# A selective scan with experts: softplus, gate, GpSimd's order, the B and C transfers, and one quarter in four

## What was changed

Softplus becomes relu(v) + ln(1 + exp(-|v|)): ScalarE does relu, abs, exp and ln for two channel tiles at a time, within the bank pj, and VectorE adds; before, VectorE copied, cut and took the maximum. ScalarE makes the first decay out of delta alone. The gate goes to VectorE, just behind the skip term, which now writes ysum. GpSimd makes edge ahead of u, and adds it to u only after a quarter; the quarter of a step comes one step later. B and C come in separate transfers, B freed by u, C by the product. In every fourth step there is no quarter: the half goes to a buffer of its own, and TensorE adds its two parts.

```diff
-DELTA_AT = (9, 10)
-Z_AT = (11, 12)
-SOFTPLUS_AT = 12
-DX_AT = 13
+DELTA_AT = (8, 10)
+SOFTPLUS_AT = (9, 12)
+DX_AT = (10, 13)
+FIRST_AT = 14
+Z_AT = (13, 14)
...
+        last_half = sb("last_half", [P, SQ * T // 2])
...
+        def quarters(g, kk):
+
+            return 3 * (GS // NQ) * g + kk // NQ * 3 + kk % NQ - FOLD_FROM // NQ * 3
...
+            def rows_of(par, h, q):
+
+                return bc_d[par:par + 1, S * h + SQ * q:S * h + SQ * q + SQ, :].rearrange("o s t -> o (s t)"
+                                                                                         ).broadcast_to([P, SQ * T])
+
+            def load_b(J, par, q):
+
+                used, stored = STEPS * (J - 1) + STEPS - NQ + q + 1, 16 * (J + 1)
+                if not isinstance(J, int):
+                    used, stored = sp.snap(sp.lower_val(used)), sp.snap(sp.lower_val(stored))
+                sp.wait_ge(bc_stored, stored)
+                if not (isinstance(J, int) and J == 0):
+
+                    sp.wait_ge(u_done, used)
+                    if isinstance(J, int) and J == 1:
+                        sp.wait_ge(own_u, len([i for i in range(STEPS - NQ + q + 1) if shared_u(0, i)]))
+                nc.sync.dma_start(bc[:, 0, SQ * q:SQ * q + SQ, :].rearrange("p s t -> p (s t)"), rows_of(par, 0, q)
+                                  ).then_inc(b_in[q], 16)
+
+            def load_c(J, par, q):
 
                 mixed, stored = STEPS * (J - 1) + STEPS - NQ + q + 1, 16 * (J + 1)
                 if not isinstance(J, int):
...
                 if not (isinstance(J, int) and J == 0):
 
                     sp.wait_ge(mul_done, mixed)
-                rows = bc_d[par:par + 1].rearrange("o (h s) t -> o h (s t)", h=2)
-                nc.sync.dma_start(bc[:, :, SQ * q:SQ * q + SQ, :].rearrange("p h s t -> p h (s t)"),
-                                  rows[:, :, SQ * q * T:SQ * (q + 1) * T].broadcast_to([P, 2, SQ * T])
-                                  ).then_inc(bc_in[q], 16)
...
+                    if k == BC_AT + 1 and not (last and ci == 1):
+                        store_bc(J + 1, 1 - ci)
+                    if k == 0 and not (first and ci == 0):
+                        load_c(J, ci, NQ - 1)
+                    if k >= STEPS - NQ and not (last and ci == 1):
+                        load_b(J + 1, 1 - ci, k - (STEPS - NQ))
+                    if k > STEPS - NQ and not (last and ci == 1):
+                        load_c(J + 1, 1 - ci, k - 1 - (STEPS - NQ))
                     if k == Z_AT[1] + 1 and not last:
                         sp.wait_ge(pj_full, pj_index(J, PJ_Z + 1) + 1)
                         load_xnT(J + 2)
-                    if k == BC_AT + 1 and not (last and ci == 1):
-                        store_bc(J + 1, 1 - ci)
-                    if k > STEPS - NQ and not (last and ci == 1):
-                        load_bc(J + 1, 1 - ci, k - 1 - (STEPS - NQ))
-                    if k == 0 and not (first and ci == 0):
-                        load_bc(J, ci, NQ - 1)
...
                 J, c, q = 2 * g + ci, k // NQ, k % NQ
                 K = GS * g + kk
-                if k == 0:
-                    pool.wait_ge(dx_ready, J + 1)
-                if c == 0:
-                    pool.wait_ge(bc_in[q], 16 * (J + 1))
-                wait(pool, scan_done, K - 1)
                 at_zero = isinstance(J, int) and J == 0
-                ins = nc.gpsimd.tensor_tensor(
-                    u[:, kk % 2, 0:states * T].rearrange("p (s t) -> p s t", s=states),
-                    dx[:, ci, c, :].unsqueeze(1).broadcast_to([P, states, T]),
-                    bc[:, 0, SQ * q:SQ * q + states, :], ALU.mult)
-                if at_zero:
-                    ins.then_inc(u_done, 1)
-                    return
-                ins.then_inc(u_main, 1)
-                if q == 0:
+                if q == 0 and not at_zero:
 
                     if c == 0:
                         pool.wait_ge(first_ready, J)
                     pool.wait_ge(carry_saved, STEPS * (J - 1) + NQ * c + NQ)
                     nc.gpsimd.tensor_tensor(edge[:, c, :], a_first[:, c, :], carry[:, c, :], ALU.mult
                                             ).then_inc(edge_ready, 1)
-                    pool.wait_ge(edge_ready, CT * (J - 1) + c + 1)
-                pool.wait_ge(u_main, K - STEPS + 1)
-                if states < SQ:
+                if q == 0 and c % 2 == 0:
+                    pool.wait_ge(dx_ready, 2 * J + c // 2 + 1)
+                if c == 0:
+                    pool.wait_ge(b_in[q], 16 * (J + 1))
+                wait(pool, scan_done, K - 1)
+                ins = nc.gpsimd.tensor_tensor(
+                    u[:, kk % 2, 0:states * T].rearrange("p (s t) -> p s t", s=states),
+                    dx[:, ci, c, :].unsqueeze(1).broadcast_to([P, states, T]),
+                    bc[:, 0, SQ * q:SQ * q + states, :], ALU.mult)
+                ins.then_inc(u_done if at_zero else u_main, 1)
+
+            def add_edge(g, kk):
+
+                ci, k = kk // STEPS, kk % STEPS
+                J, c, q = 2 * g + ci, k // NQ, k % NQ
+                if isinstance(J, int) and J == 0:
+                    return
+                if shared_u(g, kk):
                     pool.wait_ge(own_u, len([i for i in range(kk + 1) if shared_u(g, i)]))
+                pool.wait_ge(edge_ready, CT * (J - 1) + c + 1)
+                pool.wait_ge(u_main, GS * g + kk - STEPS + 1)
                 heads = u[:, kk % 2, :].rearrange("p (s t) -> p s t", s=SQ)[:, :, 0]
                 nc.gpsimd.tensor_tensor(heads, heads, edge[:, c, SQ * q:SQ * q + SQ], ALU.add).then_inc(u_done, 1)
 
...
 
                 K = GS * g + kk
                 pool.wait_ge(mul_done, K + 1)
-                wait(pool, quarter_done, K - 1 - FOLD_FROM)
-                nc.gpsimd.tensor_tensor(half[:, kk % 2, :], prod[:, kk % 2, 0:SQ * T // 2],
+                if kk % NQ == NQ - 1:
+                    pool.wait_ge(sum_done, K - 3)
+                    dst = last_half[:]
+                else:
+                    wait(pool, quarter_done, quarters(g, kk - 1))
+                    dst = half[:, kk % 2, :]
+                nc.gpsimd.tensor_tensor(dst, prod[:, kk % 2, 0:SQ * T // 2],
                                         prod[:, kk % 2, SQ * T // 2:SQ * T], ALU.add).then_inc(half_done, 1)
 
             def quarter(g, kk):
 
+                if kk % NQ == NQ - 1:
+                    return
                 K = GS * g + kk
                 pool.wait_ge(half_done, K - FOLD_FROM + 1)
                 pool.wait_ge(sum_done, K - 7)
                 nc.gpsimd.tensor_tensor(quart[:, kk % 8, :], half[:, kk % 2, 0:T], half[:, kk % 2, T:2 * T],
                                         ALU.add).then_inc(quarter_done, 1)
 
-            def gate(g, ci, c):
-
-                J = 2 * g + ci
-                if c == 0:
-                    pool.wait_ge(z_ready, J + 1)
-                pool.wait_ge(y_skip, CT * J + c + 1)
-                nc.gpsimd.tensor_tensor(gz[:, ci % 2, c, :], xin[:, ci % 2, c, :], gz[:, ci % 2, c, :],
-                                        ALU.mult).then_inc(gated, 1)
-
             def body(g, first=False, last=False):
                 for kk in range(GS):
-                    before = (g, kk - 1) if kk > 0 else (g - 1, GS - 1)
-                    folded = not ((last and kk > 0) or (first and kk - 1 < FOLD_FROM))
+                    ahead = (g, kk + 1) if kk < GS - 1 else (g + 1, 0)
                     if not (last and kk == GS - 1):
-                        make_u(g if kk < GS - 1 else g + 1, (kk + 1) % GS)
-                    if folded:
-                        halve(*before)
-                        quarter(*before)
-                    if not (first or last) and kk % 4 == 0:
-                        gate(g, (kk - 8) // STEPS, ((kk - 1) // 4 - 1) % CT)
-                    if last and kk == 0:
-                        gate(g, -1, CT - 2)
-                    if (first or last) and kk % 4 == 1 and not (first and kk in (1, GS - 3)):
-                        gate(g, (kk - 5) // STEPS, (kk // 4 - 1) % CT)
+                        make_u(*ahead)
+                    if not ((last and kk > 1) or (first and kk - 2 < FOLD_FROM)):
+                        quarter(*((g, kk - 2) if kk > 1 else (g - 1, GS + kk - 2)))
+                    if not (last and kk == GS - 1):
+                        add_edge(*ahead)
+                    if not ((last and kk > 0) or (first and kk - 1 < FOLD_FROM)):
+                        halve(*((g, kk - 1) if kk > 0 else (g - 1, GS - 1)))
...
-            def first_decay(J):
-
-                act.wait_ge(first_arg, J)
+            def first_decay(J, par):
+
+                act.wait_ge(pj_free, pj_ahead(J, PJ_DT + 1) + 1)
                 wait(act, edge_ready, CT * (J - 1))
-                nc.scalar.activation(a_first[:], a_first[:], ACT.Exp).then_inc(first_ready, 1)
+                for c in range(CT):
```

(162 more changed lines are left out.)

## The program it belongs to

```python
def mamba(xn):                               # x_in: silu of a causal convolution of 4 taps, (1, 4096, 512)
    delta = jax.nn.softplus(einsum(delta_in, dt_proj_w) + dt_proj_b)
    A = -jnp.exp(A_log)                      # (512, 16)
    def step(h, inp):
        dA = jnp.exp(dt[:, :, None] * A[None])   # dt, bt, ct, xt: delta, B, C, x_in of one row
        h = dA * h + dt[:, :, None] * bt[:, None, :] * xt[:, :, None]
        y = jnp.einsum('bds,bs->bd', h, ct) + D * xt
        return (h, y)
    return jnp.einsum('ble,de->bld', y * _silu(z), out_proj_w)

xn = _layernorm(x)                           # x: (1, 4096, 256)
out = x + mamba(xn) + moe(xn)                # moe: top 2 of 8 experts, 256 -> 1024 (gelu) -> 256
```

## Where the time went without the edit

| | |
|---|---|
| median of 3 runs | 1516.08 us (1510.91 to 1518.23) |
| the profiled execution | 1512.13 us, span 1510.3 us |
| VectorE (DVE) busy | 1259.7 us, 83% |
| GpSimd (POOL) busy | 1240.5 us, 82% |
| TensorE (PE) busy | 1180.2 us, 78% |
| ScalarE (ACT) busy | 954.5 us, 63% |
| chain that ended last | POOL 40%, PE 23%, DVE 14%, issue 11%, DMA 6%, ACT 2% |

### Profiler output for the unedited kernel

How to read it: one execution, slowest core, us unless ns; L and a number is a source line. 1 busy time by engine, 2 the same in 40 slices (tenths; PEclk the granted TensorE clock), 3 DMA queues, 4 the chain that set the end, 5 groups by cost and what they waited for, 6 DMA issues and landing times.

```text
span 1510.3 us, 22959 instructions
## 1 busy us (share of the span) xinstructions
PE 1180.2 (78%) x6118; PEld 998.0 (66%) x6119; DVE 1259.7 (83%) x1398; ACT 954.5 (63%) x1737; POOL 1240.5 (82%) x1160
## 2 busy tenths in 40 slices
PE   5776466387997989797988979797989979656555
PEld 2664354376886878786877868777878868545343
DVE  5487975689888888789988888888898888798996
ACT  1532442477877787877877777777878777543421
POOL 3135776799998989899998999799998999876795
PEclk9986877699999999999998999898999999788776
DMA  9752511834545363635345363636355453523532
GB/s 316 269 203 91 181 56 60 321 108 151 172 134 185 110 213 93 221 109 190 122 149 188 120 189 104 206 122 195 120 150 170 134 178 117 184 85 120 158 112 76
DMA packets 104530, 233.41 MB, mean 155 GB/s; under 512 B 13921, under 2 KB 61537, under 8 KB 102113
## 3 DMA queue, kind: packets, MB, share of 16 engines
q1 hardware_dynamic: 92976, 211.37, 42.8%
q0 software_dynamic: 6144, 16.79, 3.5%
q10 hardware_dynamic: 5296, 3.79, 0.9%
HBM read 190.75 MB, written 41.16 MB: 154 GB/s over the span
## 4 chain that ended last, share of the span: by engine, by line
POOL 40%; PE 23%; DVE 14%; issue 11%; DMA 6%; ACT 2%; ACTq 1%; POOLq 1%; SPq 1%; DVEq 0%
POOL u L501 21%; POOL half L528 10%; DVE hs L986 6%; PE m L1181 5%; PE pj L1116 4%; DMA bc<-bc_d 4%; PE m L1194 4%; PE ysum L1152 4%; POOL quart L536 3%; PE pj L1133 2%; DVE prod L1002 2%; POOL gz L545 2%; DMA yrows_d<-xs 2%; POOL w1s L485 2%; PE pj L1105 2%
## 5 line engine op out<-in xcount | busy, mean ns | idle before, releaser
L501 POOL TENSOR_TENSOR u<-dx,bc 128x1024 f32<-128x1024 f32 (+1 forms) x256 | 596.4, 2330 | 112.2 <-DMA bc<-bc_d 39.2
L986 DVE TENSOR_TENSOR_SCAN hs<-hs,u 128x1024 f32<-128x1024 f32 x256 | 586.8, 2292 | 121.8 <-POOL u L521 76.8
L686 ACT ACTIVATE hs<-delta,a_neg 128x256 f32<-128x256 f32 x1024 | 426.1, 464 | 279.5 <-DVE prod L1002 278.3
L1181 PE MATMUL m<-xsT,w1s 128*128 128x128 f32 x2304 | 298.1, 293 | 93.2 <-ACT xsT L662 93.2
L1181 PEld LDWEIGHTS m<-xsT,w1s 128*128 128x128 f32 x2304 | 291.3, 207 | 108.1 <-issue 97.1
L1002 DVE TENSOR_TENSOR prod<-hs,bc 128x1024 f32<-128x1024 f32 x256 | 312.9, 1222 | 0.5
L1152 PE MATMUL ysum<-prod,ident 128*128 128x256 f32 x480 | 159.3, 494 | 142.9 <-DVE xin L917 91.8
L1194 PE MATMUL m<-w2s,hT 128*128 x1152 | 260.4, 379 | 0.0
L528 POOL TENSOR_TENSOR half<-prod 128x512 f32<-128x512 f32 x196 | 248.7, 1269 | 0.0
L1194 PEld LDWEIGHTS m<-w2s,hT 128*128 128x128 f32 x1152 | 217.2, 190 | 28.6
L1152 PEld LDWEIGHTS ysum<-prod,ident 128*128 128x128 f32 x480 | 115.6, 250 | 181.3 <-issue 98.5
(11 more groups left out here) (123 smaller groups left out, 1260.0 us busy)
## 6 DMA issues: line engine op xcount, KB each, us to landing
w1s<-w SPq DMA_DIRECT2D x147, 512.0 KB, 4.1
bc<-bc_d SPq DMA_DIRECT2D x64, 1024.0 KB, 7.4
rows_d<-w1s SPq DMA_DIRECT2D x10, 1024.0 KB, 15.8
xs<-rows_d SPq DMA_DIRECT2D x74, 128.0 KB, 2.3
yrows_d<-xs SPq DMA_DIRECT2D x72, 128.0 KB, 4.2
w2s<-w SPq DMA_DIRECT2D x8, 1024.0 KB, 8.2
w2s<-x SPq DMA_DIRECT2D x8, 512.0 KB, 12.8
xnT_d<-w2s SPq DMA_DIRECT2D x16, 256.0 KB, 6.1
```

Source lines behind the costliest of these rows:

```text
L501: ins = nc.gpsimd.tensor_tensor(u[:, kk % 2, 0:states * T].rearrange("p (s t) -> p s t", s=states), dx[:, ci, c, :].unsqueeze(1).broadcast ...
L686: ins = nc.scalar.activation(hs[:, kk % 2, s * T:(s + 1) * T], delta[:, ci, c, :], ACT.Exp, scale=a_neg[:, c, SQ * q + s:SQ * q + s + 1])
L986: nc.vector.tensor_tensor_scan(hs[:, kk % 2, :], hs[:, kk % 2, :], u[:, kk % 2, :], 0.0, ALU.mult, ALU.add).then_inc(scan_done, 1)
L1181: ins = nc.tensor.matmul(bank(m, hf)[:, P * f:P * f + P], w1s[:, hi % 3, kd, P * f:P * f + P], xsT[:, kd, :], start=(kd == 0), stop=(kd == ...
```

## On the chip

Run time went down by 1.0%.

| | before | after |
|---|---|---|
| median | 1516.51 us (1510.91 to 1518.23, 5 runs) | 1500.65 us (1498.44 to 1502.53, 5 runs) |
| ratio of the times | | 0.9897, 95% interval 0.9881 to 0.9913 |
| span of the profiled execution | 1510.3 us | 1498.4 us |
| GpSimd busy | 1240.5 us, 82% | 1132.6 us, 76% |
| VectorE busy | 1259.7 us, 83% | 1232.1 us, 82% |

The account below looks back on a forecast made before the run. The prediction took GpSimd to bound the loop, then VectorE: floors 68 us lower over the middle, two thirds kept as 45 us, plus a few from head and tail, gave 1468 us, 8 times in 10 between 1442 and 1498.

Parts of the forecast that it names:

- GpSimd sets the pace of the loop, and the pace will pass to VectorE: Loop: GpSimd, busy 161.6 us of 180, falls to about 148; VectorE, at 156.2, falls to 150.5 and becomes the slowest.
- GpSimd loses 6.1 us a chunk: Loop: four gates of 0.726 us and four quarters of 0.793 us per chunk come off GpSimd.
- The wait for the B rows: Loop: a separate transfer released by GpSimd's product should remove most of the 39.2 us that GpSimd waited for these rows.
- VectorE loses 2.6 us a chunk net: Loop: VectorE drops 6.1 us per chunk of softplus and first-decay work and gains 3.5 us of additions and gates.
- ScalarE gets eight more activations per chunk: Loop: extra ScalarE work, named with other waits as a reason to keep only two thirds of the gain.
- Two thirds of the 68 us between the floors remain, 45 us: Middle, 1100 us: busy-time floors alone give 11 us per 180, some 68 us; added waits leave 45 us.
- The other way, to 1530 us: Softplus chain on the one projection bank stops VectorE 4 us twice per chunk, losing 45 us plus 15; slower: 0.04.
- Head and tail give a few more: Ahead of and behind the middle: a few us of gain on top of the 45 us.

## Looking back

### Why the prediction was right in direction and wrong in size

The forecast was 1468 us (1442 to 1498) and the time was 1500.65 us, from 1516.51. The direction was right; a third of the forecast gain came. Even the direction owes little to the reasoning: the gain was expected in the loop, and of the 11.9 us between the two profiled executions 9.8 us came ahead of the loop and behind it.

**The main cause.** The change relieved GpSimd of 90 us of work in the loop of twelve chunks, and the loop went from 1011.8 to 1009.7 us, because GpSimd was not what VectorE mostly waited for, and other waits grew as that one went. VectorE, which must do every step behind GpSimd and ScalarE, worked 877 us there before and 851 us after; of its 135 us of idle time only 57.9 us had been for GpSimd. That fell to 20.1 us, but its waits for ScalarE rose from 54.3 to 121.1 us. Of this rise 46.1 us are waits that the new softplus brings (for the logarithm and the first decay) and 17.6 us the wait for the convolution's first tap. With the old softplus put back in the changed kernel the first two are gone, the wait for the first tap stays (35.4 us, against 18.6 before the change), and the loop is 14 us shorter than before the change for 72 us less work of GpSimd.

Nearly half of the waits for ScalarE begins at TensorE. ScalarE does its work in the order of the program: it waits for TensorE's expert products to put them through gelu, and behind that gelu stand the decays, the first tap and the softplus chain that VectorE waits for. With half of TensorE's first expert products left out, VectorE's waits for ScalarE fell from 121.1 to 65.6 us and the loop by 53.2 us (one execution), at the same work of VectorE. And with the order of two of GpSimd's operations put back, VectorE's waits for GpSimd fell further, from 20.1 to 1.3 us, its waits for ScalarE rose to 146.9 us, and the kernel took the same time, 1499.6 us. One such wait on the timeline of the kernel after (start us, duration us, engine, line, operation, count, idle time and releaser):

```profile
748.18 1.91 PE L1158 MATMUL pj<-xin,w_bc 128*32 128x256 f32 x8
...
750.03 3.84 PE L1219 MATMUL m<-xsT,w1s 128*128 128x128 f32 x32
...
753.06 1.23 DVE L1036 TENSOR_TENSOR prod<-hs,bc 128x1024 f32<-128x1024 f32 x1
...
753.90 0.60 ACT L711 ACTIVATE hT<-m 128x512 f32<-128x512 f32 x1 [1.14 <-PE m L1219]
...
754.52 1.28 ACT L798 ACT_TABLE_LOAD   x1
755.81 2.47 ACT L722 ACTIVATE hs<-delta,a_neg 128x256 f32<-128x256 f32 x6
...
757.51 2.30 DVE L1020 TENSOR_TENSOR_SCAN hs<-hs,u 128x1024 f32<-128x1024 f32 x1 [3.23 <-ACT hs L722]
```

TensorE's projection of B and C runs to 750.1 us, and the expert products behind it to 753.9; gelu and the table load behind them hold the decays back to 755.81; and VectorE, done with its product at 754.3, starts its scan at 757.51, 3.23 us late. These waits of the scans are 38.8 us of the loop. They are not new: they were 35.7 us before the change, and 38.8 us too in the changed kernel with the old softplus.

**Point by point.**

- *GpSimd sets the pace of the loop, and the pace will pass to VectorE.* That the pace leaves GpSimd is right: with GpSimd's first operation of a chunk freed of its wait for the first decay (42.7 to 10.5 us) the time stayed at 1499.6 us. It passes to VectorE only in part: with one of VectorE's taps left out, 22.4 us less work, the loop fell by 7.8 us. But GpSimd's pace before was worth little: the kernel with all of the change but the softplus took 72 us of work off it and had a loop only 14 us shorter (997.7 us).
- *GpSimd loses 6.1 us a chunk.* Measured 89.7 us over twelve chunks, 7.5 each. (A chunk took 84.3 us on average; the 81 us of the forecast was one of the shorter ones.) The gates and quarters are 71.0 us of that, 5.9 each, as forecast; the other operations got a little shorter too (u from 2330 to 2309 ns). The wait for the B rows went from 35.8 to 3.8 us in the loop, as forecast.
- *VectorE loses 2.6 us a chunk net.* Measured 2.2 us. The additions took 0.69 us (estimate 0.8), the gate 0.42 us (estimate 0.48). What was missing is dx: two products of 128x512 took 1.72 us each in the loop, 41.3 us, where one of 128x1024 had taken 2.04 us, 24.5 us in all.
- *ScalarE gets eight more activations per chunk.* It gets thirteen: relu, abs, exp and ln for two pairs of channel tiles are twelve where there were two, and the first decay is four where it was one. In the loop they are 155 more instructions and 43.4 us, 3.6 us a chunk, and the sum gave them no term of their own.
- *Two thirds of the 68 us between the floors remain, 45 us.* This is the step that failed. The 68 us are GpSimd's busy time before less VectorE's after, 11 us of each 180, over 1100 us (the loop has 1012). A difference of busy times is a gain only if GpSimd's work had filled the loop, and it had not: VectorE stood idle for GpSimd for 57.9 us in all. In place of 45 us the loop gained 2.1 us: 37.8 us of waits for GpSimd, 25.9 us of work and 9.1 us of waits for TensorE went, and 66.8 us of waits for ScalarE and 3.6 us for the C rows came. The third that was held back, some 23 us, stood for all waits that would grow.
- *The other way, to 1530 us: VectorE stops 4 us for the logarithm twice per chunk, which costs 60 us.* (Twice 4 us in each of the twelve chunks would be 96 us.) It stops 0.6 and 1.4 us, 23.7 us in all, and 1.9 us per chunk for the first decay, 22.4 us. The first is largely a true loss: with abs left out it fell to 5.7 us, the loop by 11.9 us, and the kernel took 1486.9 us. What the second costs was not tried alone. Against them stand 28 us of VectorE's work and 9 us of its waits for TensorE that the new softplus saves. Net it costs little when the rest of the change is there: with the old softplus put back the loop took 997.7 us, 12.0 us less, but 7.3 us of that lie in its first group and only make up for a later start; the last five groups took 831.0 us against 835.8, and the kernel 1497.2 us against 1500.65.
- *Head and tail give a few more.* They gave most of what came: 6.9 us at the end, and 3.0 us ahead of the loop (7.7 us in the first group, less a start that is 4.7 us longer). With the new softplus alone in the kernel before, the end was 8.4 us shorter and the kernel took 1498.2 us. The start is longer in every kernel with the new softplus: 79.8 to 84.6 us to the first product in six profiled executions, against 75.1 and 76.6 in two with the old one. Why was not tried, nor why the end is shorter.

Not settled is how much each of VectorE's waits would give by itself, and where some of the time lies: the medians differ by 16 us and the profiled spans by 12, and with the new softplus alone by 18 and 10.

### What to carry to other kernels

Before taking work off the engine with the highest busy share, add up for the next engine in the hand-over its busy time and its waits by releaser: only its waits for the relieved engine can go (here 58 of 135 us), and they go only as far as no other engine stands right behind. Where four engines are each 77 to 91% busy, as in this loop, with one or two buffers between them, a forecast should be made per step, and work moved to another engine counted at its full length wherever it is queued ahead of an operation that the pace needs. A change of several parts should be read part by part: here each half alone was worth 18 to 19 us, and both together 16.

### What the runs showed of the hardware

The product dx, with both inputs and its output in SBUF, varied from 691 to 2947 ns for the same shape, and the addition of the logarithm, with one input in PSUM, stayed between 674 and 689 ns (the three numbers are shortest, median and longest, in ns):

```profile
L930 DVE TENSOR_TENSOR dx<-delta,xin x32: 691/1714/2947, 58.4 to 1376.9; 128x512 f32<-128x512 f32 x32
...
```

```profile
L924 DVE TENSOR_TENSOR delta<-delta,pj x32: 674/687/689, 57.6 to 1370.7; 128x512 f32<-128x512 f32 x32
...
```

One instance beside GpSimd's operations, on the timeline of the kernel after:

```profile
680.75 2.36 POOL L533 TENSOR_TENSOR u<-dx,bc 128x1024 f32<-128x1024 f32 x1 [0.26 <-DVE hs L1020]
...
681.95 1.72 DVE L930 TENSOR_TENSOR dx<-delta,xin 128x512 f32<-128x512 f32 x1
...
683.06 1.18 POOL L572 TENSOR_TENSOR quart<-half 128x256 f32<-128x256 f32 x1
...
```

VectorE's product begins 1.20 us into GpSimd's u and ends 0.56 us after it, and GpSimd's next operation, the quarter, takes 1.18 us in place of 0.73 us. Of the 32 products 29 begin while a u is running, and each ends 0.55 to 0.56 us behind that u, whatever was left of it. The shortest product, with nothing in its way, takes 0.69 us; so splitting it in two paid for the wait twice. The Trainium skill, page "SBUF — State Buffer", section "SBUF: two separate sides", says that a VectorE operation with two SBUF inputs and a GpSimd operation that reads SBUF lock each other out for the whole instruction, whichever starts first; these rows agree with it. The old product for the first decay, 64 elements on each partition, fits it too: in the kernel before it took 1363 ns on average, about 0.74 us where it began within a quarter of GpSimd's and about 2.37 us where it began within a u, and in the changed kernel with the old softplus, where it met neither but once, 0.21 to 0.27 us in the other 14 of 15.
